# Graph layer: unrolled chunks, a third tile taken from columns, and a two-column bitwise copy on VectorE

### What is the reference?

```python
h = jnp.maximum(_layernorm(x, axis=-1), 0.0)
row, col = (edge_index[0], edge_index[1])          # src, dst
out = jnp.concatenate([h[row], edge_attr], axis=1)
out = jax.nn.selu(out @ W1a + b1a) @ W1b + b1b
summed = jax.ops.segment_sum(out, col, num_segments=h.shape[0])
counts = jax.ops.segment_sum(jnp.ones((out.shape[0],), out.dtype), col, num_segments=h.shape[0])
mean = summed / jnp.maximum(counts, 1.0)[:, None]
g = jnp.concatenate([h, mean, u[batch]], axis=1)   # batch is all zeros
x = x + (jax.nn.selu(g @ W2a + b2a) @ W2b + b2b)
```

### What does the change do?

- The hardware loops over chunks are written out on every engine, and counts of waits are constants.
- Three tiles of each chunk, not two, have no gather: 22 gathers for 23. With the same 48 rows fetched singly, 336 edges a chunk are copied as columns for 208: 168 by VectorE (88) and 168 by ScalarE (120).
- On VectorE one instruction takes two columns. The two columns are its two operands per partition, each at the address of a register: over the constants (-1, 0) it computes (-1 and a) xor b in the first place and (0 and a) xor b = b in the second. Once a chunk, the seconds are copied out and an xor with them leaves a.
- The results of the nodes are stored by SyncE, not by ScalarE's queue; the index lists have four buffers, not two.
- The wait of ScalarE for the columns of the chunk before stands ahead of its first turn of copies, not ahead of its first Exp; VectorE's own wait for them is gone.

```diff
-LEFT_TILES = ((2, 4), (4, 4))
-LEFT = len(LEFT_TILES) * TILE
+LEFT_TILES = (((2, 4), (3, 4), (4, 4)), ((2, 4), (3, 4), (4, 4)))
 ROWS = 48
-DVE_TURNS = (20, 16, 16, 16, 20)
-ACT_TURNS = (24, 24, 24, 24, 24)
+DVE_TURNS = ((36, 32, 32, 32, 36), (36, 32, 32, 32, 36))
+ACT_TURNS = ((40, 40, 36, 32, 20), (40, 40, 36, 32, 20))
...
-        idx = [sb(f"idx{b}", [128, CHUNK_TILES], I32) for b in range(2)]
+        idx = [sb(f"idx{b}", [128, CHUNK_TILES], I32) for b in range(4)]
...
+            def store_nodes(m):
+                sp.dma_start(out[m * M:(m + 1) * M, :], o_st[:, m % 2, :]).then_inc(o_out[m % 2], 16)
...
+            def step(c):
+                par = c % 2
+                if c + 2 < CHUNKS:
+                    load_idx(c + 2)
                 sp.wait_ge(z_ok, (c - 1) * CG)
                 load_edges(c, par)
-                if waits:
+                if c >= 4:
                     sp.wait_ge(nd.o, c - 2)
+                    store_nodes(c - 4)
                 load_nodes(c - 2, par, hx_in[par])
...
-            gather_chunk(2, 0, 2, first=True)
-            gather_chunk(3, 1, 2, first=True)
-            with pool.Fori(0, (CHUNKS - 5) // 2) as i:
-                gather_chunk(i * 2 + 4, 0, i + 3)
-                gather_chunk(i * 2 + 5, 1, i + 3)
-            gather_chunk(CHUNKS - 1, 0, (CHUNKS + 1) // 2)
+            for c in range(2, CHUNKS):
+                gather_chunk(c)
...
@@ ScalarE
-            def fill(par, q):
-                at = sum(ACT_TURNS[:q])
-                for e0, n in runs(ACT_COLS[at:at + ACT_TURNS[q]]):
+            def fill(c, par, q):
+                if q == 0:
+                    act.wait_ge(list_in[par], (c + 1) // 2 * 48)
+                    act.sem_inc(fill_step, 1)
+                    if c >= RAW:
+                        act.wait_ge(cols_ok, c - 1)
+                        act.sem_inc(fill_step, 1)
+                at = sum(ACT_TURNS[par][:q])
+                for e0, n in runs(ACT_COLS[par][at:at + ACT_TURNS[par][q]]):
...
-                if fills and q == 0:
-                    act.wait_ge(list_in[1 - par], 48 if isinstance(c, int) else (turn[0] + (1 + par)) * 48)
-                    if not (isinstance(c, int) and c < RAW):
-                        act.wait_ge(cols_ok, c - 1)
                 nc.scalar.activation(E[:, slot, :], Z[:, slot, :], ACT.Exp, bias=ln_alpha[:, :])
...
                 exp_relu(c, par, 4, fills=fills, later=True)
-                node_store(m, par, nd, o_out[par])
...
@@ VectorE
-                    for e, value in zip(range(e0, e0 + n), listed):
-                        k = e - DVE_COLS[0]
-                        last = nc.vector.tensor_reduce(out=dve_ps[:, k:k + 1], in_=pairs[:, held_at(value, PAIRS_AT, NODES // 2)],
-                                                       op=ALU.add, axis=AX.X)
+                    for e in range(0, n, 2):
+                        k = e0 + e - DVE_COLS[par][0]
+                        a, b = (pairs_i[:, held_at(value, PAIRS_AT, NODES // 2)] for value in listed[e:e + 2])
+                        last = nc.vector.tensor_scalar(dve_ps[par][:, k:k + 2].bitcast(I32), both_ps, a, b,
+                                                       ALU.bitwise_and, ALU.bitwise_xor)
...
             def choose_halves(c, par):
                 dve.wait_ge(dve_filled, c - 1)
-                at = slice(DVE_COLS[0], DVE_COLS[-1] + 1)
-                nc.vector.tensor_tensor(cols[:, par, at], dve_ps, half[:, par, at], ALU.mult)
+                at = slice(DVE_COLS[par].start, DVE_COLS[par].stop)
+                mixed = dve_ps[par][:, 0:len(DVE_COLS[par])].bitcast(I32).rearrange("p (k j) -> p k j", j=2)
+                second = seconds[:, 0:len(DVE_COLS[par]) // 2]
+                link(nc.vector.tensor_copy(second, mixed[:, :, 1]))
+                link(nc.vector.tensor_tensor(mixed[:, :, 0], mixed[:, :, 0], second, ALU.bitwise_xor))
+                nc.vector.tensor_tensor(cols[:, par, at], dve_ps[par][:, 0:len(DVE_COLS[par])], half[:, par, at], ALU.mult)
                 dve.wait_ge(act_filled, c - 1)
...
-                    if fills:
-                        dve.wait_ge(cols_ok, c - 1)
-                        dve.sem_inc(cols_step, 1)
```

More of the change, by code:

```diff
@@ L65 @@
 NODE_Y = 128
-LEFT_TILES = ((2, 4), (4, 4))
-LEFT = len(LEFT_TILES) * TILE
+LEFT_TILES = (((2, 4), (3, 4), (4, 4)), ((2, 4), (3, 4), (4, 4)))
 ROWS = 48
-ROWS_AT = LEFT - ROWS
-DVE_COLS = range(0, 88)
-ACT_COLS = range(88, ROWS_AT)
-DVE_TURNS = (20, 16, 16, 16, 20)
-ACT_TURNS = (24, 24, 24, 24, 24)
-assert sum(DVE_TURNS) == len(DVE_COLS) and sum(ACT_TURNS) == len(ACT_COLS)
+COLS = [len(tiles) * TILE - ROWS for tiles in LEFT_TILES]
+COLS_MAX = max(COLS)
+LEFT = COLS_MAX + ROWS
+DVE_TURNS = ((36, 32, 32, 32, 36), (36, 32, 32, 32, 36))
+ACT_TURNS = ((40, 40, 36, 32, 20), (40, 40, 36, 32, 20))
+DVE_COLS = [range(0, sum(turns)) for turns in DVE_TURNS]
+ACT_COLS = [range(sum(turns), n) for turns, n in zip(DVE_TURNS, COLS)]
+assert all(sum(turns) == len(which) for turns, which in zip(ACT_TURNS, ACT_COLS))
+DVE_MAX = max(map(len, DVE_COLS))
+ACT_MAX = max(map(len, ACT_COLS))
 ROUND = 8388608.0
@@ L78 @@
 M = NODES // CHUNKS
-GATHERS = [GT - sum(g == q for g, _ in LEFT_TILES) for q in range(CG)]
-LAST_GATHERS = GATHERS[CG - 1]
+GATHERS = [[GT - sum(g == q for g, _ in tiles) for q in range(CG)] for tiles in LEFT_TILES]
+LAST_GATHERS = [of_group[CG - 1] for of_group in GATHERS]
 assert M * CHUNKS == NODES and M <= 128
@@ L159, in build @@
         spare = (TILES + GROUPS + 3) // 4 * 4
[L160 to L168, removed]
+        half = x_sb[:, spare:spare + 2 * COLS_MAX].rearrange("p (b e) -> p b e", b=2)
+        pair_at = spare + 2 * COLS_MAX
+        pair = [x_sb[0:1, pair_at + b * (COLS_MAX):pair_at + (b + 1) * (COLS_MAX)].bitcast(I32) for b in range(2)]
+        assert COLS_MAX % 8 == 0 and pair_at + 2 * (COLS_MAX) <= NT * D
+        window_at = sq[0:1, :, :, :].rearrange("p b t d -> p (b t d)")[:, 0:8 * CHUNKS].bitcast(I32)
+        scratch = hot[0:CHUNKS, :, :, :].rearrange("p q t w -> p (q t w)")
+        left = scratch[:, 0:LEFT].bitcast(I32)
+        pair_of = left[:, 0:COLS_MAX]
+        row_of = scratch[:, LEFT:LEFT + ROWS].bitcast(I32)
+        whole = Z[0:CHUNKS, :, :].rearrange("p b d -> p (b d)")[:, 0:COLS_MAX]
+        even = whole
+        odd = E[0:CHUNKS, :, :].rearrange("p b d -> p (b d)")[:, 0:COLS_MAX]
         late_mask = x_sb[:, TILES:TILES + GROUPS]
@@ L186, in build @@
         iota_ps = ps[:, 5, 0:WIN]
-        dve_ps = ps[:, 5, BANK - len(DVE_COLS):BANK]
-        act_ps = ps[:, 3, 0:len(ACT_COLS)]
+        pairs_i = pairs[:, :].bitcast(I32)
+        both_ps = ps[:, 5, WIN:WIN + 2].bitcast(I32)
+        dve_ps = [ps[:, 5, BANK - (b + 1) * DVE_MAX:BANK - b * DVE_MAX] for b in range(2)]
+        act_ps = [ps[:, 3, 0:ACT_MAX]] * 2
         due_ps = ps[:, 5, WIN + 2 * LT:WIN + 2 * LT + CHUNKS]
@@ L242, in build @@
         cols_step = sem("cols_step")
+        fill_step = sem("fill_step")
         dve_filled = sem("dve_filled")
@@ L248, in build @@
         ea_in = [sem(f"ea_in{b}") for b in range(2)]
-        idx_in = [sem(f"idx_in{b}") for b in range(2)]
+        idx_in = [sem(f"idx_in{b}") for b in range(4)]
         raw_in = [sem(f"raw_in{b}") for b in range(len(RAW_TILES))]
@@ L344, in _, with load_idx, gathered @@
         def _(sp):
-            def load_idx(c, par):
-                sp.dma_start(idx[par][:, :], src_t[:, bass.ds(c * CHUNK_TILES, CHUNK_TILES)]).then_inc(idx_in[par], 16)
+            def load_idx(c):
+                if c >= 4:
+                    for signal, count in gathered(c - 4):
+                        sp.wait_ge(signal, count)
+                        sp.sem_inc(rows_step, 1)
+                sp.dma_start(idx[c % 4][:, :], src_t[:, c * CHUNK_TILES:(c + 1) * CHUNK_TILES]).then_inc(idx_in[c % 4], 16)
+            def gathered(c):
+                if c < RAW:
+                    return [(raw_in[j], 16 * RAW_TILES[j]) for j in range(len(RAW_TILES))
+                            if raw_first[j] < (c + 1) * CHUNK_TILES]
+                return [(g_in[c % 2 * CG + CG - 1], c // 2 * (16 * LAST_GATHERS[c % 2]))]
             def load_edges(c, par):
@@ L422, in step @@
                     load_lists(c + 1, 1 - par)
-                sp.wait_ge(row_list_in[par], lists * 16)
+                sp.wait_ge(row_list_in[par], c // 2 * 16)
                 sp.sem_inc(rows_step, 1)
-                if waits:
-                    sp.wait_ge(zg_ok, c * CG + (LEFT_TILES[-1][0] + 1 - RING))
+                if c >= 4:
+                    sp.wait_ge(zg_ok, c * CG + (LEFT_TILES[par][-1][0] + 1 - RING))
                     sp.sem_inc(rows_step, 1)
                 fetch_rows(par)
[L429 to L434, removed]
-                    load_row_list(c + 2, par)
[L437 to L441, removed]
+                if c + 2 < CHUNKS:
+                    load_row_list(c + 2, par)
+            load_idx(2)
+            load_idx(3)
```

(112 more changed lines are left out.)

53 lines of the change are left out of this document (27 added, 26 removed).

### Where does the old version spend its time?

One profiled execution on the slowest core, in us unless ns is written; L12 is line 12 of the kernel. 1 busy time (PEld: TensorE's weight loads), 2 busy tenths in 40 slices (PEclk: granted clock), 3 DMA queues, 4 the chain that ended last, 5 costly groups with the idle time before them and its releaser, 6 DMA issues.

```text
span 3645.1 us, 89270 instructions
## 1 busy us (share of the span) xinstructions
PE 2414.8 (66%) x14225; PEld 2337.7 (64%) x14225; DVE 1766.9 (48%) x14540; ACT 2107.7 (58%) x16618; POOL 2717.4 (75%) x2887
## 2 busy tenths in 40 slices
PE   5876666666666666666666766666666666766666
PEld 4876666666666666666666666666666666666665
DVE  6554544444544444444444544445444444444443
ACT  5665655555655555555555655555555555655554
POOL 6577777777777777777777777777777777777775
PEclk9555555555555555555555555555555555555555
DMA  7333323233323333322333323333333332333331
GB/s 177 65 63 70 61 60 60 60 70 61 61 60 60 61 70 61 60 60 60 66 63 64 61 61 61 61 70 62 61 61 61 71 62 61 61 61 64 66 64 34
DMA packets 197752, 236.65 MB, mean 65 GB/s; under 512 B 125011, under 2 KB 141378, under 8 KB 189445
## 3 DMA queue, kind: packets, MB, share of 16 engines
q1 hardware_dynamic: 91386, 136.38, 17.2%
q0 software_dynamic: 92128, 94.52, 14.0%
q10 hardware_dynamic: 14058, 4.23, 0.6%
HBM read 224.89 MB, written 9.98 MB: 64 GB/s over the span
## 4 chain that ended last, share of the span: by engine, by line
POOL 68%; issue 23%; DMA 2%; SPq 2%; DVE 1%; PE 1%; POOLq 1%; ACT 0%; DVEq 0%; ACTq 0%
POOL G L484 68%; DMA G<-message_table,idx 1%; SPq L375 1%; POOLq L506 1%; PE ps L1071 1%; DMA W_pair<-W1a 0%; DVEq L868 0%; SPq L370 0%; DMA message_table<-G 0%; POOLq L507 0%; DVE ps L873 0%; PE ps L1117 0%; DVE Z L912 0%; POOLq L515 0%; ACT sq L545 0%
## 5 line engine op out<-in xcount | busy, mean ns | idle before, releaser
L484 POOL DMA_INDIRECT G<-message_table,idx x2829 | 2669.1, 943 | 889.6 <-issue 856.9
L631 ACT COPY ps<-pairs 128x1 f32 x14760 | 1406.2, 152 | 783.1 <-issue 782.7
L1103 PE MATMUL ps<-hot,S 128*65 128x32 f32 x6250 | 794.7, 294 | 1165.4 <-DVE acc L891 1157.0
L1103 PEld LDWEIGHTS ps<-hot,S 128*65 128x65 f32 x6250 | 741.5, 228 | 1235.1 <-DVE S L921 1234.8
L1117 PE MATMUL ps<-W_edge,ea 65*128 65x64 f32 x6250 | 1450.2, 419 | 0.9 <-DVE flag L994 0.5
L1117 PEld LDWEIGHTS ps<-W_edge,ea 65*128 65x128 f32 x6250 | 1402.1, 332 | 1.2 <-DVE flag L994 0.6
L873 DVE TENSOR_REDUCE ps<-pairs 128x1 f32 x10824 | 720.7, 152 | 548.1 <-issue 545.3
L912 DVE TENSOR_TENSOR Z<-G,ps 128x320 f32<-128x320 f32 x615 | 298.8, 486 | 964.3 <-DMA G<-message_table,idx 933.4
L644 ACT ACTIVATE E<-Z,ln_alpha 128x320 f32<-128x320 f32 x625 | 350.8, 561 | 700.0 <-DVE Z L912 504.5
L921 DVE SCALAR_TENSOR_TENSOR S<-E,ps 128x320 f32<-128x320 f32 x625 | 298.5, 478 | 9.6 <-ACT ps L645 9.6
L901 DVE TENSOR_TENSOR hot<-ps,dstl 128x160 f32<-128x160 f32 x625 | 200.0, 320 | 193.3 <-issue 190.0
(11 more groups left out here) (109 smaller groups left out, 784.6 us busy)
## 6 DMA issues: line engine op xcount, KB each, us to landing
ea<-edge_t SPq DMA_DIRECT2D x125, 800.0 KB
G<-message_table SPq DMA_DIRECT2D x5904, 0.2 KB
G<-message_table,idx POOLq DMA_INDIRECT x2829
x_sb<-half_of SPq DMA_DIRECT2D x246, 52.0 KB
hx<-normed SPq DMA_DIRECT2D x125, 25.0 KB
hx<-x SPq DMA_DIRECT2D x125, 25.0 KB
out<-o_st ACTq DMA_DIRECT2D x125, 25.0 KB
idx<-src_t SPq DMA_DIRECT2D x125, 12.5 KB
```

Source lines behind the costliest of these rows:

```text
L484: pool.indirect_dma_start(dst_rows, None, table, bass.IndirectOffsetOnAxis(idx[par][:, tile:tile + 1], 0)).then_inc(signal, 16)
L631: last = nc.scalar.copy(act_ps[:, k:k + 1], pairs[:, held_at(value, PAIRS_AT, NODES // 2)])
L1103: last = mm(agg_ps, S[:, pq, t, :], hot[:, pq, t, :], start=(t == 0), stop=(t == GT - 1))
```

### What were the times without the change?

| | before |
|---|---|
| time, median of 3 runs | 3644.24 us (3640.93 to 3645.15) |
| time of the profiled execution | 3646.92 us |
| its span in the profile | 3645.1 us |
| GpSimd busy | 2717.4 us (75%) |
| TensorE busy | 2414.8 us (66%) |
| ScalarE busy | 2107.7 us (58%) |
| VectorE busy | 1766.9 us (48%) |
| granted TensorE clock | 0.511 of full speed |
| chain that ended last | POOL 68%, issue 23% |

### What did the forecast say?

GpSimd's gathers were taken as the bound, 112 + 123 x 27.4 = 3482 us; with VectorE and ScalarE within half a microsecond, handovers made it 27.9 us a chunk: 112 + 123 x 27.9 = 3544 us, range 3475 to 3690.

### Did it help?

Run time went down by 1.0%.

The changed kernel takes 3605.22 us (median of four runs, 3602.88 to 3607.21) for 3642.93 us before in the same session: a ratio of 0.9896, with a 95% interval of 0.9879 to 0.9913. It is faster by 1.0%, or 38 us. The forecast was 3544 us, about 100 us less than before, in a range of 3475 to 3690.

A forecast was written before the change was run, and what follows sets the result against it.

The forecast's parts named there:

- The direction: Whole kernel: the change makes it faster, chance 0.70; within 0.2% 0.06, slower 0.24.
- the price of a gather: GpSimd: one indirect gather costs 1.246 us, so 22 gathers make a chunk 27.4 us, where 23 made 28.7 us.
- 112 us for all that lies outside the chunks: Start and end of the kernel: about 112 us of the 3644 us, beside 123 chunks of 28.7 us.
- the price p of the pair instruction: VectorE: each of 84 two-column instructions a chunk costs p, 70 to 130 ns, likeliest 100 ns.
- A second term: VectorE besides pair instructions: 19.3 us a chunk, with 5.1 us for 80 more address loads, 1.8 us for second loads and separation.
- the forecast of 27.7 us for VectorE: VectorE's chunk: 19.3 us + 84 p, 27.7 us at p of 100 ns, in a range of 25 to 30 us.
- the forecast's slower end: VectorE: address operands do not overlap, p is 140 ns, VectorE bounds at 31 us a chunk, 3925 us; slower 0.24.
- Writing the chunks out: VectorE's loop: removes a jump of 5.62 us every two chunks, 2.8 us a chunk.
- level with GpSimd: ScalarE: 168 columns take 26.4 us, about 1 us more for the handover, 27.4 us a chunk.
- 157 ns a column: ScalarE: a turn of 24 columns takes 3.77 us from Exp to Exp, 157 ns a column with its address load.

### Where the prediction held and where it failed

**The direction and the price of a gather held.** The prediction said that GpSimd's gathers bound the kernel, at 1.246 us each, that one gather less makes a chunk 27.4 us, and that the time would be 3482 us if GpSimd stayed the bound. With the two-column instruction and the separation of its columns taken out again and all else of the change kept, the kernel took 3479.19 us, and GpSimd's gathers were the chain that ended last. That the two times lie 3 us apart is in part luck. The prediction took 112 us for all that lies outside the chunks; its own rows give 3644 - 123 x 23 x 1.2464 = 118 us, and then 3491 us for the changed kernel. Index lists that come earlier take off 18.7 us, as is told below, which leaves 3472 us, and the kernel was 7 us above that.

**The main cause of the measured outcome.** GpSimd does not stay the bound, because VectorE's two-column instruction takes 193 ns, more than the two reductions (2 x 66 ns) that would do the same. VectorE then needs 28.17 us a chunk where GpSimd needs 27.4: 16.3 us of pair instructions, 3.9 us of waiting for address loads, and the rest. The kernel gains 38 us; with reductions in its place it gains 165 us. So the instruction gives back 126 us. With only the second of its operands left out the kernel took 3476.69 us, so it is the instruction's price that makes VectorE the bound, and with constant addresses in most of the pairs and all loads kept it took 3604.95 us, so it is not the register addresses.

**The step that failed is the price p of the pair instruction.** The prediction put it between 70 and 130 ns, likeliest 100, which makes 84 of them 8.4 us. They took 16.3 us. It read from the profile that an operation with one operand per partition took 0.28 us and one without 0.22, and then counted on the operands overlapping with the instruction before; 140 ns was its price without that overlap. No such saving is seen: with one operand the distance between starts was 133 ns, with two 193 ns. The difference of the two rows is 60 ns, which added twice to 67 ns makes 187. That is hindsight: the two rows are different operations, and the runs show 60 ns for the second operand alone, not for the first. The Trainium skill, in "Vector Engine (DVE) Microarchitecture Reference", section 5.2, gives about 75 ns per instruction after overlap in the queue, for operations with one or two streams; the reductions here, at 66 ns, are near it, and the pair instruction, whose operands are not streams, is far from it.

**A second term was wrong the other way, and hid the first.** The prediction let VectorE's waiting for address loads grow with the columns: 5.1 us more for 80 more addresses at 64 ns, and 1.8 us for second loads in a turn and the separation of the columns, 19.3 us a chunk for all but the pair instructions. The price of an address was about right: a load of 24 took 1.60 us, 67 ns each. Measured were 28.17 - 16.3 = 11.9 us. The waiting fell a little, from 4.4 us a chunk before (545.3 us in 123 chunks) to 3.9 us, although the columns nearly doubled and the loads of a chunk take 11.5 us, since the second load of a turn runs while the first copies are executed; and the separation took 0.56 us. So p was 7.9 us a chunk too low, the rest 7.4 us too high, and the forecast of 27.7 us for VectorE came close to 28.17 by luck, through two errors that cancel. For the same reason the forecast's slower end, 31 us a chunk at 140 ns, did not come although the instruction was dearer than that.

**What made the forecast 61 us too low**, with those two errors nearly cancelled, is small things: 28.17 instead of 27.9 us a chunk, 33 us over 123 chunks, and the part outside the chunks, 3605.2 - 123 x 28.17 = 140 us instead of 112. The 112 us were worked out with GpSimd as the bound, and were 6 us short of what their own rows give. VectorE, now the bound, reaches its first chunk with columns at 135.7 us and its last at 3572.4 us, of a span of 3604.6 us. GpSimd issues its last gather 64 us before the end of the span, where it was 22 us in the kernel before: it has gathered ahead, and VectorE has still to work through that.

**Writing the chunks out** was said to take 2.8 us a chunk of jumps from VectorE, from one wait of 5.62 us in every second chunk. That wait is not typical of the whole run. VectorE went through two loops before, one after the other, and its waits ahead of the line that stands at the start of every group (us in total, times, longest) were these, from 200 to 1750 us and from 1850 to 3400 us of the span:

```profile
DVE hot L901 <- issue: 11.7, 27, 0.6
```

```profile
DVE hot L901 <- issue: 155.1, 54, 6.7
```

In the first loop a jump cost about 0.43 us, in the second 3.0 to 6.7 us. Over the run these waits are 190.0 us, 1.5 us a chunk and not 2.8, so the prediction took off 1.3 us too much. They are gone in the changed kernel; had they stayed, VectorE would have needed about 29.7 us a chunk, which is worked out, not tried. The Trainium skill, in "Runtime: NRT & Kernel Launch", section "Instruction fetch mechanics", says that a taken branch whose target is not in the two pages of instructions at hand has to wait until that page is fetched. The waits of the second loop agree with that, and the written-out kernel shows none like them; the 0.43 us of the first loop show a jump without such a stall, and why the two loops differ is open.

What the prediction did not see is that the index lists now come earlier: with the chunks written out, the other small edits kept and the division of work of before, the time was 3625.25 us, 18.7 us less than before, and GpSimd's waits for lists fell from 27.9 to 6.4 us. In the changed kernel this doesn't add up, because GpSimd waits for VectorE there.

**ScalarE** was said to be level with GpSimd at 27.4 us a chunk, from 157 ns a column. That term was too large, without harm to the forecast. With reductions on VectorE and the same 168 columns on ScalarE, GpSimd's gathers were the chain, and ScalarE waited 517.4 us for VectorE's sums, 4.2 us a chunk, so it needed about 23 us. The 157 ns came from a turn of 24 columns with its Exp and Relu, and Exp and Relu come once in a turn, however many columns it has. In that kernel a turn of 40 took 4.82 us from Exp to Exp, 121 ns a column:

```profile
2019.54 0.56 ACT L653 ACTIVATE E<-Z,ln_alpha 128x320 f32<-128x320 f32 x1
...
2020.61 3.81 ACT L644 COPY ps<-pairs 128x1 f32 x40 [0.20 <-issue]
2024.36 0.56 ACT L653 ACTIVATE E<-Z,ln_alpha 128x320 f32<-128x320 f32 x1
```

### What carries over to other kernels?

An instruction that does the work of two is worth it only when its distance to the next, not its count, is less than theirs; here the second operand per partition cost 60 ns, nearly as much as one more reduction (66 ns). Where work moves off the bound to engines with slack, the sum of the receiving engine has to hold separately what it executes and what it waits for ahead of it: the first grows with the work, the second may be hidden by it. A wait read at one place of a trace is a price only when its total over the run agrees, and a median only when the durations are of one kind. An experiment that makes addresses constant can take their loads away as well; the number of instructions shows it.

### What did the runs show of the hardware?

- On VectorE a 128x2 integer operation from and to PSUM took 133 ns from start to start with one operand per partition and 193 ns with two, a 128x1 reduction 66 ns. Register addresses made no difference: 193 ns with constant addresses as well.
- A load of 24 addresses into registers took 1.60 us, of 12 addresses 0.85 us, of 8 addresses 0.60 us, 67 to 75 ns an address, and ran while earlier copies were still executed: of 11.5 us of such loads a chunk, 3.9 us were seen as waiting with the pairs and 4.9 us with the reductions.
- In the first of VectorE's two hardware loops a jump showed as a wait of about 0.43 us, in the second as one of 3.0 to 6.7 us.
